# A state-space mixer with a mixture of experts: paired broadcast loads, and five token chunks in place of four

**Profile.** How to read it: one execution, slowest core, us unless ns; L and a number is a source line. 1 busy time by engine, 2 the same in 40 slices (tenths; PEclk the granted TensorE clock), 3 DMA queues, 4 the chain that set the end, 5 groups by cost and what they waited for, 6 DMA issues and landing times.

```text
span 323.3 us, 3382 instructions
## 1 busy us (share of the span) xinstructions
PE 241.1 (75%) x775; PEld 119.3 (37%) x775; DVE 203.6 (63%) x358; ACT 177.4 (55%) x258; POOL 174.5 (54%) x182
## 2 busy tenths in 40 slices
PE   2556281082762297199999986999899999999994
PEld 2322130020320242045544533464355555555551
DVE  3664087568885897539889986889985342332321
ACT  1646646677289364575888867886331562222220
POOL 2467344979558876736664596476673543123100
PEclk9995967565697579679999999999999999999999
DMA  7900899995986699973657799547431005210000
GB/s 224 386 3 20 220 241 241 252 279 155 251 197 165 187 216 277 263 192 94 169 141 199 211 285 266 138 136 200 168 90 29 3 2 162 72 60 0 0 0 32
DMA packets 26146, 50.32 MB, mean 156 GB/s; under 512 B 3056, under 2 KB 3312, under 8 KB 25744
## 3 DMA queue, kind: packets, MB, share of 16 engines
q1 hardware_dynamic: 26128, 50.12, 57.5%
HBM read 46.90 MB, written 3.21 MB: 155 GB/s over the span
## 4 chain that ended last, share of the span: by engine, by line
PE 36%; DMA 16%; POOL 14%; issue 14%; DVE 9%; ACT 7%; SPq 1%; POOLq 0%; DVEq 0%; ACTq 0%
DMA decay<-delta_rows 12%; PE p_dve L824 11%; PE p_out L834 10%; POOL hc L662 8%; PE p_act L815 3%; DVE h L575 3%; PE p_act L817 3%; PE p_act L816 3%; DVE p_dve L560 2%; ACT L324 2%; POOL h2w L702 2%; PE p_y L783 2%; DMA dxb<-dx_rows 2%; DVE zbuf L534 2%; ACT xn L353 1%
## 5 line engine op out<-in xcount | busy, mean ns | idle before, releaser
L662 POOL TENSOR_TENSOR hc<-h,cb 128x512 f32<-128x512 f32 x64 | 82.2, 1288 | 29.9 <-DVE h L575 29.6
L617 DVE TENSOR_TENSOR hid<-silu_up,p_dve 128x512 f32<-128x512 f32 x64 | 43.5, 682 | 63.9 <-PE p_dve L824 63.8
L702 POOL TENSOR_TENSOR h2w<-h,wrow 128x512 f32<-128x512 f32 x32 | 40.7, 1273 | 59.0 <-PE p_dve L824 45.3
L418 ACT ACTIVATE decay<-decay,neg_a 128x512 f32<-128x512 f32 x64 | 44.8, 718 | 49.8 <-DMA decay<-delta_rows 49.5
L824 PE MATMUL p_dve<-h2w,w 128*128 128x512 f32 x128 | 65.7, 602 | 3.0 <-POOL h2w L702 3.0
L834 PE MATMUL p_out<-hid,wo 128*128 128x512 f32 x128 | 66.5, 608 | 0.0
L445 ACT ACTIVATE silu_up<-p_act 128x512 f32<-128x512 f32 x64 | 37.3, 596 | 52.9 <-PE p_act L817 27.8
L575 DVE TENSOR_TENSOR_SCAN h<-decay,h,p_dve 128x512 f32<-128x512 f32 x48 | 61.4, 1278 | 1.3
L324 ACT ACT_TABLE_LOAD x39 | 50.0, 1283 | 1.4 <-PEq L880 0.7
L815 PE MATMUL p_act<-h_hi,w_hi 128*128 128x512 f32 x64 | 42.5, 663 | 10.9 <-ACT silu_up L445 10.9
L560 DVE TENSOR_TENSOR p_dve<-dxb,p_b 128x512 f32<-128x512 f32 x64 | 43.6, 681 | 11.1 <-DMA dxb<-dx_rows 9.0
(11 more groups left out here) (98 smaller groups left out, 224.2 us busy)
## 6 DMA issues: line engine op xcount, KB each, us to landing
decay<-delta_rows SPq DMA_DIRECT2D x64, 256.0 KB, 5.1
dxb<-dx_rows SPq DMA_DIRECT2D x64, 256.0 KB, 5.0
wrow<-gate_rows SPq DMA_DIRECT2D x32, 256.0 KB, 5.1
h<-in_w SPq DMA_DIRECT2D x1, 1024.0 KB, 7.3
w<-in_w SPq DMA_DIRECT2D x1, 1024.0 KB, 10.7
wo<-in_wo SPq DMA_DIRECT2D x1, 1024.0 KB, 12.4
delta_rows<-delta SPq DMA_DIRECT2D x4, 256.0 KB, 2.0
dx_rows<-dx SPq DMA_DIRECT2D x4, 256.0 KB, 3.1
```

What stands on the lines that cost most here:

```text
L418: nc.scalar.activation(slot, slot, ACT.Exp, scale=neg_a[:, g:g + 1]).then_inc(s["decayed"], 1)
L617: dve.tensor_tensor(hid[:, n % NU, 0:w], silu_up[:, n % NSU, 0:w], bank_[:, 0:w], ALU.mult).then_inc(s["multiplied"], 1)
L662: pool.tensor_tensor(hc[:, n % NHC, 0:w], h[:, k, 0:w], cb[:, c % 2, 0:w], ALU.mult).then_inc(s["hc_ready"], 1)
L702: pool.tensor_tensor(h2w[:, e % NHW, 0:w], h2[:, c % 2, 0:w], wrow[:, e % NW, 0:w], ALU.mult).then_inc(s["h2w_ready"], 1)
```

**Old kernel.**

| | value |
|---|---|
| median of 3 runs | 324.35 us (322.3 to 325.23) |
| profiled execution, its own time | 325.21 us |
| its span | 323.3 us |
| PE busy | 241.1 us, 75% |
| DVE busy | 203.6 us, 63% |
| ACT busy | 177.4 us, 55% |
| POOL busy | 174.5 us, 54% |
| DMA | 50.32 MB, mean 156 GB/s |

**Computes.**

```python
def forward(x):                                   # x: 1 x 2048 tokens x 128
    h = layernorm(x) * (1 + ca) + sa
    xc = silu(causal_conv4(h) + conv_b)           # per channel, 4 taps
    delta = softplus(xc @ Wd.T + bd)              # 2048 x 128
    Bm, Cm = xc @ Wb.T, xc @ Wc.T                 # 2048 x 16 each
    for t in range(2048):                         # state: 128 channels x 16
        state = exp(A * delta[t]) * state + delta[t] * xc[t] * Bm[t]
        y[t] = (state * Cm[t]).sum(over 16)
    x = x + ga * ((y * sigmoid(h @ Wg.T + bg)) @ Wo.T + bo)
    h = layernorm(x) * (1 + cb) + sb
    w = softmax of the top 2 of 8 router logits, scattered to 8 experts
    return x + gb * sum(w[e] * ((silu(h @ w0[e]) * (h @ w1[e])) @ wo[e]) for e in range(8))
```

**Change tried.** The token chunks are 256, 512, 512, 512 and 256. The two scratch arrays are one, in which a channel's delta and delta*x lie side by side, and one transfer per group (`bc`) reads both into one of six slots; before there were seven slots for delta and six for delta*x. Gate rows are read for two experts in one transfer, into two slots of two rows in place of four slots of one. ScalarE loads the table of exponentials ahead of `z`. The lists of pieces are new for every engine and for the PSUM banks; the diff below shows their beginnings and leaves the rest out.

```diff
-SZ = (512, 512, 512, 512)
+SZ = (256, 512, 512, 512, 256)
...
-ND, NX, NW, NHC, NHW, NSU, NU = 7, 6, 4, 7, 3, 4, 4
+ND, NW, NHC, NHW, NSU, NU = 6, 2, 7, 3, 4, 4
...
     "sp": """
-        dst:0 xst:0 bc:0*3 bx:0*6 bc:0 bx:0 bc:0*3 bx:0 bc:0*2 bx:0 bc:0 bx:0 bc:0 bx:0 bc:0 bx:0 bc:0 bx:0 bc:0 dst:1
+        dst:0 xst:0 bc:0*11 dst:1 bc:0 xst:1 bc:0*4 bc:1*11 dst:2 bc:1 xst:2 bc:1*4 bc:2*2 wst:0 bc:2 wb:0 bc:2 wb:0
...
     "pe": """
-        norm1:0 proj:0 gate:0 b:0 c:0 z:0 norm1:1 conv:1 norm1:2 conv:2 z:1 sum:0 z:2 c:1 sum:0 norm1:3 gate:1 sum:0
-        b:1 conv:3 sum:0 c:2 attn:0 z:3 gate:2 norm2:0 sum:1 logits:0 sum:1 wT:0 up:0*6 sum:1 lin:0*2 down:0 b:2 up:0
+        norm1:0 proj:0 gate:0 z:0 b:0 c:0 norm1:1 conv:1 gate:1 z:1 c:1 norm1:2 conv:2 sum:0 norm1:3 sum:0 b:1 sum:0
+        z:2 conv:3 sum:0 c:2 attn:0 gate:2 norm1:4 sum:1 norm2:0 z:3 logits:0 sum:1 up:0*2 wT:0 up:0*4 sum:1 b:2
...
-        decay = sb("decay", [P, ND, TC])
-        dxb = sb("dxb", [P, NX, TC])
+        pair = sb("pair", [P, ND, 2, TC])
...
-        wrow = sb("wrow", [P, NW, TC])
+        wrow = sb("wrow", [P, NW, 2, TC])
...
+        def decay_of(n, w):
+
+            return pair[:, n % ND, :, :].rearrange("p a t -> p (a t)")[:, 0:w]
+
+        def dx_of(n, w):
+            return pair[:, n % ND, :, :].rearrange("p a t -> p (a t)")[:, w:2 * w]
...
DST
...
                 if kind == "z":
+                    exp_table()
                     bank_ = full(piece)
...
-                    act.wait_ge(s[f"dec_in{n % ND}"], 16 * (n // ND + 1))
+                    act.wait_ge(s[f"pair_in{n % ND}"], 16 * (n // ND + 1))
                     g = GROUPS[k]
-                    slot = decay[:, n % ND, 0:w]
+                    slot = decay_of(n, w)
...
-                    dve.wait_ge(s[f"dxb_in{n % NX}"], 16 * (n // NX + 1))
+                    dve.wait_ge(s[f"pair_in{n % ND}"], 16 * (n // ND + 1))
...
-                    dve.tensor_tensor(bank_of(piece)[:, 0:w], dxb[:, n % NX, 0:w], p_b[:, 0:w],
+                    dve.tensor_tensor(bank_of(piece)[:, 0:w], dx_of(n, w), p_b[:, 0:w],
...
-                    dve.tensor_tensor_scan(h[:, k, 0:w], decay[:, n % ND, 0:w], bank_[:, 0:w], first,
+                    dve.tensor_tensor_scan(h[:, k, 0:w], decay_of(n, w), bank_[:, 0:w], first,
...
-                    pool.wait_ge(s[f"wrow_in{e % NW}"], 16 * (e // NW + 1))
+                    half = e // 2
+                    pool.wait_ge(s[f"wrow_in{half % NW}"], 16 * (half // NW + 1))
+                    row = wrow[:, half % NW, :, :].rearrange("p a t -> p (a t)")[:, e % 2 * w:(e % 2 + 1) * w]
```

More of the change, by code:

```diff
@@ L62 @@
-        bx:3 wst:1 bc:3 bx:3 wb:1*4 bc:3*2 out:0 bx:3*2 wb:1 bc:3 bx:3 bc:3 wb:1 bx:3 wb:1*2 bc:3 bx:3 bc:3 bx:3 bc:3
-        bx:3 bc:3 bx:3 bc:3 bx:3 bc:3 bx:3 bc:3 wst:2 bx:3 bc:3 bx:3 wb:2*7 out:1 wb:2 wst:3 wb:3*7 out:2 wb:3 out:3""",
-    "pe": """
-        norm1:0 proj:0 gate:0 b:0 c:0 z:0 norm1:1 conv:1 norm1:2 conv:2 z:1 sum:0 z:2 c:1 sum:0 norm1:3 gate:1 sum:0
-        b:1 conv:3 sum:0 c:2 attn:0 z:3 gate:2 norm2:0 sum:1 logits:0 sum:1 wT:0 up:0*6 sum:1 lin:0*2 down:0 b:2 up:0
[L67 to L78, removed]
@@ L79 @@
-    "act": """
[L80 to L86, removed]
@@ L87 @@
-    "dve": """
[L88 to L100, removed]
@@ L101 @@
-    "pool": """
[L102 to L107, removed]
@@ L108 @@
-    "bank": """
[L109 to L113, removed]
+        dst:0 xst:0 bc:0*11 dst:1 bc:0 xst:1 bc:0*4 bc:1*11 dst:2 bc:1 xst:2 bc:1*4 bc:2*2 wst:0 bc:2 wb:0 bc:2 wb:0
@@ new lines @@
+        bc:2 dst:3 wb:0 bc:2*2 wb:0 bc:2 xst:3 bc:2*5 wst:1 bc:2 wb:1 bc:2 wb:1 bc:2 out:0 bc:3 wb:1 bc:3*3 wb:1 dst:4
+        bc:3 xst:4 bc:3*9 wst:2 bc:3 wb:2 bc:3 wb:2 bc:4 out:1 bc:4*2 wb:2 bc:4 wb:2 bc:4*3 wst:3 bc:4*2 wb:3 bc:4
+        wb:3 bc:4*3 wb:3 bc:4*2 wb:3 bc:4 out:2 wst:4 wb:4*4 out:3 out:4""",
+    "pe": """
+        norm1:0 proj:0 gate:0 z:0 b:0 c:0 norm1:1 conv:1 gate:1 z:1 c:1 norm1:2 conv:2 sum:0 norm1:3 sum:0 b:1 sum:0
+        z:2 conv:3 sum:0 c:2 attn:0 gate:2 norm1:4 sum:1 norm2:0 z:3 logits:0 sum:1 up:0*2 wT:0 up:0*4 sum:1 b:2
+        lin:0*2 down:0 lin:0 sum:1 down:0 lin:0 up:0 c:3 attn:1 down:0 lin:0 down:0 lin:0 up:0 gate:3 lin:0 down:0*2
+        lin:0 up:0 down:0 lin:0 up:0 lin:0 down:0 norm2:1 down:0 lin:0 up:0 sum:2 logits:1 down:0 lin:0 down:0 lin:0
+        up:0 conv:4 up:0*2 down:0 wT:1 up:0 down:0 lin:0 up:0 lin:0 down:0 lin:0 up:1 down:0 sum:2 up:1 z:4 down:0
+        up:1 yT:0 lin:1*2 up:1 down:1 sum:2 lin:1 down:1 lin:1 up:1 down:1 lin:1 up:1 down:1 lin:1 up:1 down:1 b:3
+        lin:1 down:1 sum:2 up:1 lin:1 attn:2 down:1 up:1 gate:4 lin:1 down:1 lin:1 up:1 down:1 up:1 lin:1 norm2:2
+        down:1 up:1 sum:3 lin:1 logits:2 down:1 up:1 lin:1 up:1 down:1 lin:1 down:1 up:1 lin:1 down:1 up:1 wT:2 up:2
+        lin:1 up:2 down:1 sum:3 up:2 down:1 up:2 yT:1 up:2 c:4 lin:2*2 sum:3 lin:2 down:2 lin:2 down:2 lin:2 down:2
+        lin:2 down:2 lin:2 up:2 down:2 up:2 sum:3 up:2 lin:2 attn:3 lin:2 down:2 up:2 down:2 lin:2 down:2 lin:2
+        norm2:3 lin:2 up:2 down:2 up:2 b:4 logits:3 down:2 lin:2 up:2 down:2 up:2 lin:2 down:2 up:2*2 wT:3 lin:2
+        down:2 up:2 down:2 up:3 lin:2 up:3 sum:4 up:3 down:2 up:3 down:2 lin:3*2 down:3 lin:3 up:3 down:3 up:3 down:3
+        sum:4 lin:3 yT:2 sum:4 down:3 up:3 lin:3 up:3 lin:3 down:3 up:3 down:3 up:3 sum:4 up:3 attn:4 up:3 lin:3*2
+        down:3 up:3 down:3 norm2:4 lin:3*2 logits:4 down:3 up:3 down:3 up:3 lin:3 up:3 lin:3 down:3 lin:3 wT:4 down:3
+        lin:3 down:3 lin:3 down:3 lin:3 down:3 up:4 down:3 lin:4 up:4 lin:4 yT:3 down:4 up:4 lin:4 down:4 up:4 lin:4
+        down:4 up:4 lin:4 down:4 up:4 lin:4 down:4 up:4 lin:4 down:4 up:4 lin:4 down:4 up:4 lin:4 down:4 up:4 lin:4
+        down:4 up:4 lin:4 down:4 up:4 lin:4 down:4 up:4 lin:4 down:4 up:4 lin:4 down:4 up:4 lin:4 down:4 up:4 lin:4
+        down:4*2 yT:4""",
@@ new lines @@
+    "act": """
+        tok1:0 norm1:0 weights:0*4 gate:0 xc:0 z:0 c:0 exp:0 ln:0 tok1:1 norm1:1 tok1:2 conv:1 gate:1 decay:0 z:1
+        decay:0 exp:1 decay:0 ln:1 decay:0 c:1 decay:0 norm1:2 decay:0 tok1:3 decay:0*6 norm1:3 tok1:4 decay:0*4
+        conv:2 decay:1*2 z:2 decay:1 exp:2 decay:1 ln:2 decay:1*2 c:2 decay:1 conv:3 decay:1 tok2:0 decay:1 norm1:4
+        decay:1*2 gate:2 norm2:0 decay:1 z:3 top:0 decay:1 exp:3 decay:1 ln:3 decay:1 up:0*2 wT:0 up:0*2 decay:1
+        decay:2*5 up:0*3 decay:2 c:3 decay:2*2 up:0 gate:3 tok2:1 up:0*2 norm2:1 up:0 decay:2*3 top:1 up:0 conv:4
+        up:0*2 wT:1 up:0 decay:2*2 up:0 up:1*2 yT:0 up:1 decay:2 z:4 decay:2 exp:4 decay:2 ln:4 decay:3 up:1 decay:3*2
+        up:1*2 decay:3 up:1 decay:3*2 up:1 decay:3 up:1 gate:4 tok2:2 up:1*2 decay:3 norm2:2 decay:3*2 up:1*3 top:2
+        decay:3*2 up:1*2 wT:2 up:2 decay:3*2 up:2 yT:1 up:2*2 decay:3 c:4 decay:3 decay:4*2 up:2 decay:4*3 up:2*2
+        decay:4 up:2*2 tok2:3 norm2:3 up:2*3 top:3 up:2*3 wT:3 decay:4 up:2 up:3*2 decay:4*3 yT:2 up:3*2 decay:4*5
+        up:3*2 decay:4 up:3*5 tok2:4 up:3 norm2:4 up:3*2 top:4 up:3*2 wT:4 up:4 yT:3 up:4*15 yT:4""",
@@ new lines @@
+    "dve": """
+        rep:0 diag:0 stat1:0 mods:0 fold:0 conv:0*3 proj:0 conv:0 stat1:1 stat1:2 stat1:3 sft:0 stat1:4 delta:0
+        mix:0*3 scan:0 mix:0 scan:0 mix:0 scan:0 mix:0 scan:0 mix:0 scan:0 delta:1 mix:0 scan:0 mix:0 scan:0 mix:0
+        scan:0 mix:0 scan:0 mix:0 scan:0 mix:0 scan:0 mix:0 scan:0 mix:0 scan:0 mix:0 scan:0*2 mix:1 scan:0 mix:1
+        scan:1 mix:1 scan:1 mix:1 scan:1 gated:0 scan:1 attn:0 mix:1 stat2:0 scan:1 mix:1 delta:2 scan:1 mix:1 scan:1
+        mix:1 scan:1 mix:1 scan:1 logits:0 mix:1 eq:0 scan:1 recip:0 mix:1 scan:1 mix:1 scan:1 mix:1 scan:1 mix:1
+        scan:1 mix:1 delta:3 scan:1 mix:1 scan:1 mix:2 lin:0 scan:2 lin:0 mix:2 gated:1 lin:0 scan:2 lin:0 mix:2
+        attn:1 scan:2 stat2:1 lin:0*2 mix:2 lin:0 scan:2 lin:0 mix:2 lin:0 scan:2 lin:0 mix:2 lin:0 scan:2 logits:1
+        eq:1 mix:2 recip:1 scan:2 lin:0 mix:2 lin:0 scan:2 lin:0 mix:2 lin:0 scan:2 mix:2 scan:2 lin:0 mix:2 scan:2
+        yT:0 mix:2 scan:2 lin:1 mix:2 lin:1 scan:2 mix:2 scan:2 lin:1 delta:4 mix:2 lin:1 scan:2 lin:1 mix:2 lin:1
+        scan:2 mix:3 lin:1 scan:3 mix:3 gated:2 scan:3 mix:3 attn:2 lin:1 stat2:2 scan:3 lin:1 mix:3 scan:3 lin:1*2
+        mix:3 scan:3 mix:3 scan:3 logits:2 eq:2 lin:1*2 mix:3 scan:3 lin:1 recip:2 mix:3 scan:3 mix:3 lin:1 scan:3
+        mix:3 lin:1 scan:3 mix:3 scan:3 mix:3 scan:3 yT:1 mix:3 scan:3 lin:2 mix:3 lin:2 scan:3 lin:2 mix:3 lin:2
+        scan:3 lin:2 mix:3 scan:3 lin:2 gated:3 lin:2 attn:3 stat2:3 lin:2*4 logits:3 eq:3 lin:2 mix:4 scan:4 recip:3
+        lin:2*2 mix:4 scan:4 mix:4 lin:2 scan:4 mix:4 scan:4 mix:4 scan:4 mix:4 lin:2 scan:4 mix:4 scan:4 mix:4 scan:4
+        mix:4 lin:3 scan:4 lin:3 mix:4 scan:4 lin:3 mix:4 scan:4 mix:4 scan:4 mix:4 scan:4 lin:3 yT:2 mix:4 scan:4
+        mix:4 scan:4 lin:3 mix:4 lin:3 scan:4 gated:4 attn:4 stat2:4 lin:3*4 logits:4 eq:4 lin:3 recip:4 lin:3*5
+        lin:4*2 yT:3 lin:4*14 yT:4""",
```

(54 more changed lines are left out.)

**After the run.** Faster: a run takes 4.2% less time than it did.

The changed kernel takes 311.86 us (median of 4 runs, 308.75 to 316.08) against 324.79 us for the kernel before on the same chip: the ratio is 0.958 with a 95% interval of 0.948 to 0.969. Measured again beside the experiments it took 313.74 us, a ratio of 0.967 (0.958 to 0.976). It is faster, by 3 to 4%. The experiments ran in two batches on two chips, on which the kernel before took 324.31 and 324.80 us; halved transfers, six slots and the wide chunk last were in the second.

The account below looks back on a forecast made before the run. The prediction took TensorE to bound the later kernel and starve earlier, with transfers limiting the scans from 45 to 92 us. It summed 324.35 - 6 - 10 - 3 - 2 + 4 to about 307 us, range 297 to 319 us.

Parts of the forecast that it names:

- What bounds the kernel: Whole kernel: TensorE bounds the later part, 74.7 of 80 us busy from 160 to 240 us, and starves ahead of that.
- The earlier start: Before the first scan: a half-width first chunk shortens the chain of narrow operations and its 5.0 us load, 6 us gained.
- The experts some 20 us sooner: From 92 to 160 us: the first chunk's mixer ends earlier, so about 10 of 24.5 us TensorE idleness is filled.
- Fewer and longer transfers: Loads of delta and delta*x, 45 to 92 us: paired transfers twice as long may run faster, 3 us gained, estimated.
- The closing steps: End of the kernel: the last chunk of half width shortens the closing steps by perhaps 2 us.
- Fixed costs of one more chunk: Whole kernel: one chunk's more fixed costs and shorter instructions add 4 us.
- The other side: End chunks' narrow matmuls exceed half time, and shared slots delay loads until the scan: 329 us; slower by over 1%, 0.06.

**Why the prediction was right in direction and range, and where it missed.**

The prediction was 307 us (297 to 319) with a chance of 0.87 of a gain of over 1%; measured were 311.9 us, against 324.8 before. The main cause of the measured gain is the division into five unequal chunks with the order of work that goes with it: a narrow chunk at the front starts the experts early, and a narrow one at the end leaves less TensorE work behind the last scan. With the five chunks and their lists, but separate loads of delta and delta*x, the kernel took 302.3 us, 22 less than before; with the same chunk sizes put as 512, 512, 512, 256, 256 it took 328.0 us, and as 256, 256, 512, 512, 512 it took 336.7, both with lists written for the other order. Sizes and lists weren't measured apart, nor were the gate rows read for two experts and the earlier table load, which also stand in the 302.3 us. The paired loads work against the gain and take 11 to 14 us back.

- **What bounds the kernel: right.** The prediction held that TensorE is saturated late and starved early, and that filling its early idle time is the gain. TensorE idled 82.2 us of the span before and 61.8 after; up to 160 us it idled 72.0 and 51.9; from 160 to 240 us it is 76.6 of 80 us busy after.
- **The earlier start, put at 6 us: right mechanism, too small.** The prediction laid it to the shorter chain of narrow operations ahead of the first scan. The first scan starts at 31.5 us in place of 40.8, 9.3 us earlier.
- **The experts some 20 us sooner, 10 us of TensorE idleness filled: too small.** Their first activation starts at 87.1 us in place of 118.3. The prediction took 1.96 us of VectorE for a group, 31 us for the first chunk's sixteen (half of which is nearer 16 than the 17 us that it counted), though it held itself that transfers limit the scans. These scans were spread over 42.1 us, and half the chunk takes 21.4, so that the mixer is done 9.3 + 20.7 = 30 us sooner. The idleness from 92 to 160 us fell from 24.5 to 10.4 us (68 - 27.3 - 30.3), so 14 us were filled.
- **Fewer and longer transfers, 3 us gained: wrong, and the step that failed.** It was argued from the DMA share of 0.96 that transfers limit the scans, and a transfer twice as long was counted only as a gain. With each pair read in two halves, and slots, layout and waits for the stores left as they are, the kernel took 300.2 us in place of 313.7; with wholly separate loads it took 302.3. The term was +11 to +14 us and not -3. Longer pieces weren't faster: a piece of 4 KB took 259 ns, one of 2 KB in the kernel before 124. In this schedule from 45 to 92 us whole pairs moved 227 GB/s, halves 252, and the kernel before 237. Yet whole pairs moved 262 GB/s there with the wide chunks first, so the size alone doesn't make the rate low. Whether the cost is the rate, or that the exponential waits for the whole pair to land (6.2 us, against 4.9 for a half), stays open. The Trainium skill, page "DMA: Bandwidth & Descriptors", section "Bandwidth", has the rule to batch transfers to at least 1 MiB for three quarters of the peak, beside measurements of transfers issued from GpSimd. No broadcast read here is that large or issued from there, so no run tests the rule itself; the step from 256 to 512 KB, towards that size, made this kernel slower.
- **The closing steps, 2 us shorter: too narrow a view.** The prediction thought of the last steps alone. The narrow last chunk shortens the whole stretch behind the last scan, which was 80 us long and is 50. That isn't a gain of 30 us, as the last scan comes 20 us later; the 10 us that are left are the whole kernel's gain, and what part is this term's no run shows. The narrow end is needed with these lists all the same, for with the sizes 256, 256, 512, 512, 512 the kernel takes 23 us more.
- **Fixed costs of one more chunk, 4 us: probably too small, but not isolated.** TensorE's busy time grew by 9.3 us, and ScalarE loaded its tables 53 times in place of 39. At 1283 ns each that is 18 us more of ScalarE; the share of the table loads in the chain of waits went from 2% to 5%. The Trainium skill, page "ScalarE: Activation LUTs", section "What ACT_TABLE_LOAD costs", states the same 1283 ns for one load, and the trace agrees.
- **The other side, 329 us by narrow matmuls that take more than half the time of wide ones, and by slots held until the scan: neither came.** Where TensorE runs without a gap at full clock near the end, a block of experts' matmuls takes 1.21 us with 256 tokens and 2.41 us with 512 (steps between the starts of its activations), so half. The early blocks, at a lower clock, weren't compared. And the slots cost nothing as long as the transfers are short: halved transfers into the same slots run as fast as wholly separate ones, and six slots for delta in place of seven took 302.7 us beside 302.3. With whole pairs the number of slots wasn't varied.

That the total came within 5 us is partly luck, as two errors cancelled. The sum without its term for the transfers, 324.35 - 6 - 10 - 2 + 4, gives 310 us where separate loads measured 302.3: the chunks gave 8 us more than was counted. The transfers were off by some 14 us the other way.

**What to carry to other kernels.**

When one engine is saturated at the end and starved at the start, make both the first and the last chunk small: the first sets how soon it gets work, the last how much is left when its feeders are done, and with the lists tried here neither was enough without the other. Don't merge two transfers because their bytes lie side by side: where loads limit a pipeline that is already kept full, look at when the first consumer may start as well as at the rate, and measure the merged form by itself, with the slots left alone. A change of several parts that gains as a whole can hold a part that loses; here leaving one part out about doubled the gain.

**What the runs showed of the hardware that was not expected.**

- The rate of the broadcast reads didn't follow their size, and the kernel's time didn't follow the rate. From 45 to 92 us, reads mostly of 512 KB moved 227 GB/s in the changed kernel (313.7 us) and 262 with the wide chunks first (328.0 us); reads mostly of half the size moved 252 GB/s as halves of a pair (300.2 us) and 241 as separate loads in six slots (302.7 us). The shares of busy DMA engines were 0.94, 1.04, 0.91 and 0.97.
- In the kernel before, with its order of work kept, the pairs alone cost 46 us (370.6 us): the exponentials' idle time ahead of their loads went from 49.5 to 89.7 us. TensorE paid twice. It idled 111.9 us (369.6 - 257.7) in place of 82.2, and its 775 matmuls took 257.7 busy us in place of 241.1, at a mean granted clock of 0.82 in place of 0.89, a mixture of stretches at 1.2 and at 2.4 GHz.
